# Cross attention begun with weights on a second queue and four banks; latent products with centred weights ahead of the scores

### What does this kernel compute?

```python
# fourth phase (long cross attention), 16 heads of 8
qh = heads(layernorm(x) @ Wq.T + bq)              # 64 queries a batch
kh, vh = heads(ctx @ Wk.T + bk), heads(ctx @ Wv.T + bv)   # 1601 keys a batch
x = x + (softmax(qh @ kh.T / sqrt(8)) @ vh) @ Wo.T + bo
# seventh phase (latent attention), causal, 64 rows a batch
h = rmsnorm(layernorm(x), norm1_w)
latent = layernorm(h @ Wdkv.T, ln_g, ln_b)        # width 64
q, k, v = rope(h @ Wq.T), rope(latent @ Wuk.T), latent @ Wuv.T
mid = layernorm(x) + softmax(q @ k.T / sqrt(8), causal) @ v @ Wo.T
```

### Which lines change?

In the short attentions' helper (active in the latent phase only) the latent weights have their row mean subtracted once, so that the product needs no mean subtracted after it; the product stands ahead of the scores, the scaling moves from VectorE to ScalarE, and the transpose stands ahead of the first subtraction of maxima. In the cross attention two weights, then five more, are loaded through ScalarE's queue and three later through SyncE's; the first context is loaded in two parts, four banks instead of two take the first keys and values, the rows of ones are set for one block and copied by DMA, and the output bias is made at the end of the entry.

```diff
         w_lat = sb("w_lat", [P, 64]) if latent else None
+        w_lat0 = sb("w_lat0", [P, 64]) if latent else None
+        lat_sum = sb("lat_sum", [P, 2]) if latent else None
         wk_lat = sb("wk_lat", [P, WQK - 1, P]) if latent else None
...
         kept = sem("kept")
+        lat_summed = sem("lat_summed")
+        w_lat_ready = sem("w_lat_ready")
         lat_in_psum = sem("lat_in_psum")
...
             yield "bias", front, f
+            yield "latent", back, b + 1
             yield "scores", front, f
-            yield "latent", back, b + 1
             yield "stats", front, f + 1
+            yield "norm_latent", back, b + 1
             yield "turn_att", back, b
-            yield "norm_latent", back, b + 1
+            yield "turn_latent", back, b + 1
             yield "shift0", front, f
...
             yield "shift1", front, f
-            yield "turn_latent", back, b + 1
...
+                def normalise_latent(i, g):
+                    if latent:
+                        act.wait_ge(lat_rstd, i * GROUPS + g + 1)
+                        if i == 0 and g == 0:
+                            act.wait_ge(lat_zeroed, SLOTS)
+                        for s in slots_of(g):
+                            nc.scalar.activation(lat[s][:, 0:64], ps[s][:, 1, 3 * P:3 * P + 64], ACT.Identity,
+                                                 scale=lat_r[g][:, s % GS:s % GS + 1]).then_inc(lat_ready, 1)
+
...
-                in_order({"turn": copy_turned, "split": copy_qk, "turn_latent": copy_latent, "shift0": lambda i, g: exponential(i, g * GS),
+                in_order({"turn": copy_turned, "split": copy_qk, "norm_latent": normalise_latent, "turn_latent": copy_latent, "shift0": lambda i, g: exponential(i, g * GS),
                           "shift1": lambda i, g: exponential(i, g * GS + 1),
...
                 def normalise(i, g):
+                    center_weights(i, g)
                     dve.wait_ge(rstd_ready, i * GROUPS + g + 1)
...
-                def normalise_latent(i, g):
-                    if latent:
-                        dve.wait_ge(lat_rstd, i * GROUPS + g + 1)
-                        if i == 0 and g == 0:
-                            dve.wait_ge(lat_zeroed, SLOTS)
-                        for s in slots_of(g):
-                            at = s % GS
-                            nc.vector.tensor_scalar(lat[s][:, 0:64], ps[s][:, 1, 3 * P:3 * P + 64], lat_mv[g][:, at, 0:1],
-                                                    lat_r[g][:, at:at + 1], ALU.subtract, ALU.mult).then_inc(lat_ready, 1)
+
+                def center_weights(i, g):
+                    if latent and i == 0 and g == 0:
+                        dve.wait_ge(weights_loaded, 16 * len(loads))
+                        nc.vector.tensor_reduce(lat_sum[:, 0:1], w_lat[:], AX.X, ALU.add).then_inc(lat_summed, 1)
+                        dve.wait_ge(lat_summed, 1)
+                        nc.vector.tensor_scalar(lat_sum[:, 1:2], lat_sum[:, 0:1], 1.0 / 64, 0.0, ALU.mult, ALU.add).then_inc(lat_summed, 1)
+                        dve.wait_ge(lat_summed, 2)
+                        nc.vector.tensor_tensor(w_lat0[:], w_lat[:], lat_sum[:, 1:2].broadcast_to([P, 64]),
+                                                ALU.subtract).then_inc(w_lat_ready, 1)
...
-                in_order({"stats": stats, "normalise": normalise, "latent": latent_stats, "norm_latent": normalise_latent,
+                in_order({"stats": stats, "normalise": normalise, "latent": latent_stats,
                           "split": split_qkv, "scores": maxima, "weigh": divide, "out": finish})
...
                     if latent:
+                        if i == 0 and g == 0:
+                            pe.wait_ge(w_lat_ready, 1)
                         for s in slots_of(g):
                             pe.wait_ge(hT_ready, count(i, s))
-                            nc.tensor.matmul(ps[s][:, 1, 3 * P:3 * P + 64], hT[s][:, :, 0].rearrange("p b k -> p (b k)"), w_lat[:], start=True, stop=True).then_inc(lat_in_psum, 1)
+                            nc.tensor.matmul(ps[s][:, 1, 3 * P:3 * P + 64], hT[s][:, :, 0].rearrange("p b k -> p (b k)"), w_lat0[:], start=True, stop=True).then_inc(lat_in_psum, 1)
...
     HALVES = [(0, 800), (800, KEYS - 800)]
+    C_FIRST = 1024
     UNITS = PAIRS * NC
...
         rstd = sb("rstd", [P, 2, TILES])
+        c_first_loaded = sem("c_first_loaded")
+        kv_weights_loaded = sem("kv_weights_loaded")
         q_weights_loaded = sem("q_weights_loaded")
+        o_weights_loaded = sem("o_weights_loaded")
+        ones_loaded = sem("ones_loaded")
         pool_consts = sem("pool_consts")
...
         x_res_ready = sem("x_res_ready")
-        loads = [(w_kv, dr["w_kv4"]), (cols, dr["cols"]), (ident, dr["ident"]), (w_q, dr["w_q4"]), (w_q3, dr["w_q4_copies"]),
-                 (bq3, dr["bq4_copies"]), (w_ot, dr["w_o4"]), (brow, dr["rows"][:, ROWS.index("L1_xattn_bo")]),
-                 (w_o, dr["w_o4_pad"]), (head_mask, dr["head_mask"])]
+        first_loads = [(w_kv, dr["w_kv4"]), (cols, dr["cols"])]
+        loads = [(ident, dr["ident"]), (w_q, dr["w_q4"]), (head_mask, dr["head_mask"]), (w_q3, dr["w_q4_copies"]),
+                 (bq3, dr["bq4_copies"])]
+        late_loads = [(w_ot, dr["w_o4"]), (brow, dr["rows"][:, ROWS.index("L1_xattn_bo")]), (w_o, dr["w_o4_pad"])]
         xv = x_in.rearrange("(i t p) d -> i p t d", t=TC, p=P)
...
                 sp.dma_start(x_res[:, 0:TC], xv[0]).then_inc(x_loaded[0], 16)
-                for dst, src in loads:
-                    sp.dma_start(dst[:], src).then_inc(q_weights_loaded, 16)
-                sp.dma_start(c_t[0][:], ctx[:, 0]).then_inc(c_loaded[0], 16)
-                for i in range(1, CH):
+                sp.dma_start(c_t[0][:, 0:C_FIRST], ctx[:, 0, 0:C_FIRST]).then_inc(c_first_loaded, 16)
+                sp.dma_start(x_res[:, TC:2 * TC], xv[1]).then_inc(x_loaded[1], 16)
+                sp.dma_start(c_t[0][:, C_FIRST:KEYS], ctx[:, 0, C_FIRST:KEYS]).then_inc(c_loaded[0], 16)
+                for i in range(2, CH):
                     sp.dma_start(x_res[:, i * TC:(i + 1) * TC], xv[i]).then_inc(x_loaded[i], 16)
-                sp.dma_start(c_t[1][:], ctx[:, 1]).then_inc(c_loaded[1], 16)
                 sp.dma_start(sel[:], dr["sel"]).then_inc(consts_loaded, 16)
...
                 sp.dma_start(block_mask[:], dr["block_mask"]).then_inc(consts_loaded, 16)
+                sp.wait_ge(zeroed, 4)
+                for par in range(2):
+                    n = BLOCKS - 1 + par
+                    sp.dma_start(k_block[par][MAX_ROW:KR, BLOCKS - n:BLOCKS].bitcast(F32),
+                                 k_block[0][MAX_ROW:KR, 0:1].bitcast(F32).broadcast_to([PAIRS, n, KEYS])).then_inc(ones_loaded, 16)
+                for dst, src in late_loads:
+                    sp.dma_start(dst[:], src).then_inc(o_weights_loaded, 16)
+                sp.dma_start(c_t[1][:], ctx[:, 1]).then_inc(c_loaded[1], 16)
...
                     pool.wait_ge(zeroed_next, 2)
-                    nc.gpsimd.memset(k_block[1][MAX_ROW:KR].bitcast(F32), 1.0).then_inc(zeroed_next, 1)
-                    pool.wait_ge(zeroed_next, 3)
...
                 nc.gpsimd.memset(k_hi[:, KEYS:KEYS + 1].bitcast(F32), 0.0).then_inc(zeroed, 1)
+                pool.wait_ge(zeroed, 3)
+                nc.gpsimd.memset(k_block[0][MAX_ROW:KR, 0].bitcast(F32), 1.0).then_inc(zeroed, 1)
+                pool.wait_ge(zeroed, 4)
                 pool.wait_ge(pool_consts, 3)
...
                 keys_low(0, 3)
-                pool.wait_ge(k_lo_ready, NC)
-                nc.gpsimd.memset(k_block[0][MAX_ROW:KR].bitcast(F32), 1.0).then_inc(zeroed, 1)
-                pool.wait_ge(zeroed, 4)
                 pool.wait_ge(consts_loaded, 48)
...
                 spread_first(1, 1)
+                zero_next()
+                pool.wait_ge(h_ready, TILES)
                 pool.wait_ge(o_bias_ready, 1)
                 for i in range(CH):
-                    pool.wait_ge(h_ready, (i + 1) * TC)
                     at = x_res[:, i * TC:(i + 1) * TC]
                     nc.gpsimd.tensor_tensor(at, at, o_bias[:].unsqueeze(1).broadcast_to([P, TC, P]), ALU.add).then_inc(x_res_ready, 1)
-                zero_next()
                 pool.wait_ge(q_ready, CH)
...
+                for dst, src in first_loads:
+                    act.dma_start(dst[:], src).then_inc(kv_weights_loaded, 16)
+                for dst, src in loads:
+                    act.dma_start(dst[:], src).then_inc(q_weights_loaded, 16)
+                act.wait_ge(kv_weights_loaded, 16 * len(first_loads))
                 act.wait_ge(q_weights_loaded, 16 * len(loads))
...
                 nc.scalar.activation(bq3_scaled[:], bq3[:], ACT.Copy, scale=SCALE).then_inc(bq_ready, 1)
-                act.wait_ge(o_bias_in_psum, 1)
-                nc.scalar.activation(o_bias[:], ps_b[:, 0, 0:P], ACT.Copy).then_inc(o_bias_ready, 1)
                 act.wait_ge(bq_ready, 2)
...
```

(52 more changed lines are left out.)

### What does the profiler show before the change?

One profiled execution on the slowest core, in us unless ns is written; L12 is line 12 of the kernel. 1 busy time (PEld: TensorE's weight loads), 2 busy tenths in 40 slices (PEclk: granted clock), 3 DMA queues, 4 the chain that ended last, 5 costly groups with the idle time before them and its releaser, 6 DMA issues. The chain is left out here.

```text
span 1741.0 us, 47602 instructions
## 1 busy us (share of the span) xinstructions
PE 1575.5 (90%) x17010; PEld 1262.4 (73%) x17010; DVE 1135.7 (65%) x2712; ACT 965.6 (55%) x1878; POOL 610.2 (35%) x613
## 2 busy tenths in 40 slices
PE   7979686996799999999999999999996996887998
PEld 5645564674478888888888888888885675665666
DVE  5656474563668778778777777787783774775444
ACT  4445353432477777777777777777773333443432
POOL 3431463112833434434434434334331432431000
PEclk9989898998799999999999999999998997998999
DMA  1120112002435545455454454454441001001100
GB/s 45 32 61 1 52 40 88 19 23 60 112 77 132 128 124 127 123 131 121 124 133 118 123 128 124 124 129 124 124 112 33 16 17 44 23 26 62 44 18 19
DMA packets 101948, 137.49 MB, mean 79 GB/s; under 512 B 27480, under 2 KB 71769, under 8 KB 101342
## 3 DMA queue, kind: packets, MB, share of 16 engines
q1 hardware_dynamic: 96374, 132.95, 30.1%
q10 hardware_dynamic: 5480, 3.27, 0.7%
HBM read 46.97 MB, written 10.49 MB: 33 GB/s over the span
## 5 line engine op out<-in xcount | busy, mean ns | idle before, releaser
L1994 DVE TENSOR_REDUCE xattn_part_max<-xattn_ring 128x1 f32<-128x400 f32 (+1 forms) x1024 | 518.0, 566 | 180.1 <-PE xattn_ring L2115 171.3
L1905 ACT ACTIVATE xattn_expo<-xattn_ps_b 128x512 f32<-128x512 f32 (+1 forms) x832 | 442.9, 603 | 105.2 <-PE xattn_ps_b L2138 101.7
L2138 PE MATMUL xattn_ps_b<-xattn_q_block,xattn_k_block 104*128 104x256 f32 (+1 forms) x1664 | 343.1, 300 | 2.2 <-DVE xattn_q_block L2006 1.5
L2115 PE MATMUL xattn_ring<-xattn_k_hi,xattn_q_bd_r 128*128 128x400 f32 (+1 forms) x1024 | 323.0, 376 | 7.6 <-DVE xattn_part_max L1994 6.6
L2138 PEld LDWEIGHTS xattn_ps_b<-xattn_q_block,xattn_k_block 104*128 104x128 f32 (+1 forms) x1664 | 279.5, 185 | 42.0 <-issue 18.2
L1812 POOL TENSOR_TENSOR xattn_k_lo<-xattn_k_full,xattn_k_hi 128x400 fp32r<-128x400 f32 (+1 forms) x128 | 133.7, 1045 | 473.4 <-ACT xattn_k_full L1877 468.7
L2153 PE MATMUL xattn_ps_o<-xattn_expo,xattn_v 128*32 128x128 f32 x6656 | 208.3, 274 | 0.0
L2115 PEld LDWEIGHTS xattn_ring<-xattn_k_hi,xattn_q_bd_r 128*128 128x128 f32 x1024 | 171.8, 190 | 30.3 <-issue 15.8
L2153 PEld LDWEIGHTS xattn_ps_o<-xattn_expo,xattn_v 128*32 128x32 f32 x6656 | 173.9, 110 | 26.4 <-issue 21.8
L2103 PE MATMUL xattn_ring<-xattn_w_kv,xattn_c 128*128 128x128 f32 (+1 forms) x832 | 115.2, 277 | 0.0
L2103 PEld LDWEIGHTS xattn_ring<-xattn_w_kv,xattn_c 128*128 128x128 f32 (+1 forms) x832 | 106.2, 190 | 11.4 <-issue 1.5
(11 more groups left out here) (432 smaller groups left out, 2592.3 us busy)
## 6 DMA issues: line engine op xcount, KB each, us to landing
xattn_k_block<-xattn_k_hi SPq DMA_DIRECT2D x256, 100.1 KB, 2.2
xattn_c<-ctxT SPq DMA_DIRECT2D x32, 800.5 KB, 4.2
xattn_k_block<-xattn_k_hi SPq DMA_DIRECT2D x256, 100.0 KB, 2.2
xattn_k_block<-xattn_k_lo SPq DMA_DIRECT2D x128, 100.1 KB, 2.2
xattn_k_block<-xattn_k_lo SPq DMA_DIRECT2D x128, 100.0 KB, 2.2
ffn0m_w<-moe_w SPq DMA_DIRECT2D x2, 1024.0 KB, 6.0
ffn1m_w<-moe_w SPq DMA_DIRECT2D x2, 1024.0 KB, 5.9
xattn_x<-x SPq DMA_DIRECT2D x16, 64.0 KB, 2.0
```

What stands on the lines that cost most here:

```text
L1905: nc.scalar.activation(expo[n % EXPOS][0:kn, half * 512:half * 512 + 512], ps_b[0:kn, h % SCORES], ACT.Exp).then_inc(exp_ready, 1)
L1994: nc.vector.tensor_reduce(part_max[:, j, c:c + 1], src[:, 0:CK[c][1]], AX.X, ALU.max).then_inc(first_max, 1)
L2115: nc.tensor.matmul(dst[:, 0:w], q_bd_r[par][:, j * Q:(j + 1) * Q], k_hi[:, a:a + w], start=True, stop=True).then_inc(first_in_psum, 1)
L2138: m = nc.tensor.matmul(ps_b[0:kn, h % SCORES, blk % 2 * BC:(blk % 2 + 1) * BC], k_block[par][:, blk, k0:k0 + kn], q_block[par][:, blk * BC ...
```

### How fast was the old version?

| | us |
|---|---|
| median of three runs | 1742.59 (1742.42 to 1744.85) |
| the profiled execution, its span | 1742.81, 1741.0 |
| cross attention: first transfer issued | 425.43 |
| ScalarE's first instruction, after the last weight landed | 432.64 |
| first key product, first scores | 436.62, 450.36 |
| first product of the second pass | 488.04 |
| GpSimd's memset of 8 x 6404, its additions of the output bias | 5.43; 3.72 for three |
| latent phase: first transfer issued, first transpose | 1461.04, 1468.61 |
| latent phase: projections of three halves begin | 1473.87, 1500.51, 1515.32 |

### What was expected?

Both changed stretches were taken to end on a chain, not on one engine's load. Cross attention 11.5 us less and latent attention 11 us less gave 1742.6 - 22 = 1720.6, with a little kept back 1721 us, range 1710 to 1731.

### What happened to the run time?

Run time went down by 1.2%.

The changed kernel takes 1723.78 us (median of four runs, 1721.47 to 1724.55) against 1743.72 us for the kernel before in the same series: a ratio of 0.9883, 95% interval 0.9866 to 0.9900. It is faster by some 20 us.

A forecast was written before the change was run, and what follows sets the result against it.

The forecast's parts named there:

- 11.5 us off the cross attention: Cross attention: earlier first scores, 6 us less before the second pass, plus 2 us for the output bias; sum 11.5 us less.
- 11 us off the latent phase: Latent attention: projections sooner in eight halves, 13 us, against 1.8 us more waiting for weights; sum 11 us less.
- The step that failed: Cross attention entry: first key product at about 430.3 instead of 436.62 us, ScalarE's chain following it to first scores, 6.5 us earlier.
- the four banks: Cross attention entry: four banks take about 1 us more from the gaps of ScalarE's chain before the first scores.
- Six microseconds less between first scores and second pass: Cross attention: memset and bias additions leave the normalisations, GpSimd's spreads and zeroing move under the second group; 6 of about 15 us.
- two for the output bias: Cross attention: the output bias now stands between the spread maxima and the first second-pass product, plus 2 us.
- 1.6 us in each of eight halves: Latent half-rounds: statistics and GpSimd's power move ahead into VectorE's gap and under the maxima; projection 1.6 us sooner, 13 us altogether.
- the wait on the weights: Latent attention: VectorE waits for the weights before its first normalisation, plus 1.8 us.
- The way to lose that was named: Projections held by exponentials queued behind latent copies, GpSimd's late work delaying VectorE as before: 1747 us; chance of slower 0.02.

### Why was the prediction right in its sum, and where a step was wrong?

The main cause of the measured outcome is in the latent phase, 12.7 of the 19.7 us: the path from the maxima of one group to the next projection is 1.8 us shorter in a half-round (3.58 instead of 5.40). That leaves about 1.5 us, since the latent product now stands ahead of the scores and the maxima begin 9.7 instead of 9.3 us after a projection. Two things together make it so: the latent product and statistics stand ahead of the maxima, and the scaling by the standard deviation, which needs no mean once the weights are centred, is done by ScalarE. With the latent part alone changed the kernel took 1728.05 us against 1741.55, and the phase 128.2 us. With only the order put back, and ScalarE left to scale, the kernel took 1752.97 us, slower than before the change, and the phase 155.4 us, 14.7 more than before. With VectorE left to scale in the new order the phase took 142.2 us, 1.5 more than before, 1.1 of it the wait on the centred weights. Neither half gains alone; together they gain 12.7 us.

Point by point:

- The prediction took 11.5 us off the cross attention and 11 us off the latent phase (22.5, carried on as 22) and rounded up to 1721 us. Measured were 6.6 and 12.7 us by phase, and 1723.8 us in all. The range held, but the sum came as near as it did by luck: the two parts missed with opposite sign.
- The step that failed: the prediction said that ScalarE's chain would follow the first key product and bring the first scores 7.5 us sooner (6.5 for the start, 1 for the four banks). The first key product did come 6.25 us sooner. ScalarE, however, waits for five more weights, and the last of those landed 10.9 us after the phase's first transfer (9.8 to 11.6 in five traces with these loads), against 7.2 us before. The first scores came only 4.5 us sooner. The prediction costed the second queue as if nothing beside it could delay it. With the rest of the context and half of the rows held back until the weights were in, ScalarE started after 7.0 us and the second pass began another 3.5 us sooner: the weights were late because of 0.8 MB that were issued at the same time. The Trainium skill has a reason for it in "DMA: Bandwidth & Descriptors", section "Issuing engines are not separate DMA queues": transfers started by different engines interleave on the same 16 DMA engines. The trace agrees: on a queue that was itself left as it was, a 1.5 KB transfer took 7.8 us with the 0.8 MB beside it and 3.9 without.
- The four banks were worth more than the 1 us taken: from ScalarE's first key copy to the first scores pass 8.9 us instead of 11.9. Part of that is that TensorE had filled the banks while ScalarE waited for the weights; with the weights in time the same stretch took 10.7 us, so by estimate (11.9 less 10.7) some 1.2 us are the banks'. No run changed the banks alone.
- Six microseconds less between first scores and second pass, less two for the output bias, was right: 37.68 us became 33.67. In it VectorE normalises two groups of four tiles while GpSimd works beside it. The first group fell from 5.80 to 2.09 us; the second did not fall (4.38 to 5.45), because GpSimd's spreading of the queries into blocks and its zeroing of a buffer moved under it, as the prediction said. With the zeroing moved behind the group it took 2.82 us, and the stretch 29.1. An undisturbed group takes 1.08 us, and with the spreading's 1.90 us that makes about that time: VectorE seems to stand for the whole GpSimd instruction. In the Trainium skill, "SBUF — State Buffer", section "Who interferes with whom", the two engines share one pair of ports to the on-chip memory under an exclusive lock, which an instruction holds to its end, and VectorE's `tensor_scalar`, the operation here, can be one that takes the pair. The trace agrees in the lengths; that it is a port, no run here shows.
- The output bias costs 1.74 us on that path (from the end of VectorE's spreading of the maxima to the first product of the second pass 1.98 us instead of 0.24), near the 2 us taken. With its two products moved into TensorE's wait for the last maxima the distance was 0.25 us.
- In the latent phase the prediction took 1.6 us in each of eight halves, 13 us, less 1.8 for the wait on the weights. The count was too high: there are seven intervals between projections, of which the first gave 0.4 us and the other six 13.5, 2.25 each. About 1.5 us of each is the shorter path. The other 4.5 us in all is the clock: before, three of six halves took 16.3 instead of 14.8 us with part of their products at the lower level (a granted clock of 0.50 in such a stretch), and none does after. This term was missing from the sum, and it made up for the halves that were counted too many. The wait on the weights cost 1.2 us (first projection 14.01 instead of 12.83 us after the phase's first transfer).
- The way to lose that was named, exponentials queued behind the latent copies, costs about 0.2 us a half: they begin 2.31 us after the maxima instead of 2.08. It does become real when the order is put back, where they begin 4.33 us after.
- What was not foreseen: 8.5 us of the cross attention's entry became 6.6 us of its phase. In the first batch of the loop, from the first product of the second pass to the first output written, 0.9 us goes (51.98 instead of 51.05 us), and in the second, to the next output, again 0.9 (27.71 instead of 26.80). ScalarE's table load, now behind its copy of the output bias, is not shown to be the cause: with the bias made earlier the first exponential followed its product by 0.80 instead of 1.21 us, yet the first batch took 52.40 us. In four more traces whose entry has the bias where the change has it the first batch took 51.25 to 52.22 us and the second 26.81 to 27.07, so the second loss comes and goes without a change of the loop. The cause of both stays open.

### What carries over to other kernels?

When work moves to another engine, look for its place in that engine's list too: against VectorE's scaling, the same ScalarE scaling made the phase 14.1 us shorter in the new order (142.2 to 128.0) and 14.7 us longer in the old one (140.7 to 155.4), because a waiting instruction holds all that stand behind it. With the weights on a second issuing queue the first product came 6.3 us sooner here, but what was started beside the first needed bytes delayed the rest of them: issue the large, late transfers after the small, early ones have landed (that brought ScalarE's start forward by 3.9 us). And a setup operation that leaves one place has to land where it does not delay a neighbouring engine: check what runs beside its new place (GpSimd's zeroing cost VectorE's group beside it 2.6 us).

### What did the runs show of the hardware that was not expected?

- In the latent phase a path shorter by 1.5 us in about 15 went with a TensorE at 2.4 GHz throughout: the mean granted clock over six halves was 0.94 before, 1.00 after, 0.90 with the order put back, 0.95 with VectorE scaling. TensorE's busy time for the same products went with it: 81.2, 75.5, 84.8 and 79.4 us.
- The same is seen in the cross attention's entry: after an idle of 4.45 us a pair of query products took 1.91 us (mean granted clock 0.62 from 453.6 to 462.6 us), after one of 1.85 us 1.02.
- In the cross attention's entry a 1.28 us table load was followed at once by the exponential (478.26, then 479.55): the switch took only its own length on ScalarE. On the path to that exponential it cost 0.4 us, the rest being under the product that the exponential waited for.
